# Norms as one operation, score products ahead of the maxima's transposes, and expert rows scattered in the expert stage

## The diff under test

- y_d gets a row for each token and choice, with the tokens in order. Each expert block's 128 result rows are scattered there by an indirect DMA on POOL (goal_i), in the expert stage, in place of the plain store on SyncE. POOL issues six gathers first and then alternates gather and scatter.
- Rows that no expert writes have to hold zeros: ACT's queue writes 4 MB of zeros to y_d in the first attention, from the end of the weights' tile wh, and the splits of the last four chunks of the weights wait for them. Row 0 of xn_d is zero as well.
- Routing gives the token numbers a sign for the second choice, and three more vector operations make goal_i's parts ahead of the blocks' numbers.
- In place of two indirect fetches for each tile, SyncE loads each batch's rows in one plain DMA of 512 KB, both choices.
- norm2, and norm3 of all batches but the last, become one activation with scale and bias; POOL multiplies the negated mean by the inverse deviation for it.
- In scores_by_key the three products that need no maxima go first; then, at the first half, the maxima's transposes, and then the products with nmT.

```diff
-        xn_d = nc.dram_tensor("xn_d", [B * S, D], F32).ap()
-        y_d = nc.dram_tensor("y_d", [BLOCKS * P, D], F32).ap()
+        xn_d = nc.dram_tensor("xn_d", [1 + B * S, D], F32).ap()
+        y_d = nc.dram_tensor("y_d", [Y_ROWS, D], F32).ap()
...
-        pos_i = sb("pos_i", [P, 2 * TILES], I32)
+        unit = sb("unit", [P, 2])
         slot_i = sb("slot_i", [P, BLOCKS], I32)
+        goal_i = sb("goal_i", [P, BLOCKS], I32)
...
+        spare = sb("spare", [P, 2], F32, rt)
+        second = sb("second", [P, BLOCKS], F32, rt)
+        unused = sb("unused", [P, BLOCKS], F32, rt)
...
-        yg = sb("yg", [P, 2, U, 2, D])
+        yg = sb("yg", [P, 2, 2, U, D])
...
+        AHEAD, ZERO_LOADS = 6, 1 + 2 * TILES * D // ZEROS
...
@@ -418,29 +427,20 @@
             for dst, src in ((wq1_sb, wq1), (bq1_sb, bq1), (wo1_sb, wo1)):
                 sp.dma_start(dst[:], src).then_inc(l1_in, 16)
             sp.dma_start(bo1_sb[:], bo1.partition_broadcast(2)).then_inc(l1_in, 16)
-            xn_b = xn_d.rearrange("(b p u) n -> b p (u n)", p=P, u=U)
-
-            def load_xz(b):
+            xn_b = xn_d[1:, :].rearrange("(b p u) n -> b p (u n)", p=P, u=U)
+
+            sp.wait_ge(y_kept, 1)
+            for b in range(B):
                 wait(sp, xz_used, b)
-                sp.dma_start(xz[:], xn_b[b if isinstance(b, int) else bass.ds(b, 1)]).then_inc(xz_in, 16)
-
-            def store_y(i):
-                for k in range(2):
-                    if live(i, k, 0):
-                        wait(sp, y_kept, 2 * i + k + 1)
-                        rows = cols(2 * i + k, P)
-                        sp.dma_start(y_d[rows, :], y_sb[:, k, :]).then_inc(y_stored[k], 16)
-
-            store_y(0)
-            load_xz(0)
-            with sp.Fori(1, B) as i:
-                store_y(i)
-                load_xz(i)
-            with sp.Fori(B, PAIRS - 1) as i:
-                store_y(i)
-            store_y(PAIRS - 1)
+                sp.dma_start(xz[:], xn_b[b]).then_inc(xz_in, 16)
             sp.wait_ge(y_done, BLOCKS)
             sp.dma_start(bf_sb[:], bf.partition_broadcast(3)).then_inc(bf_in, 16)
+            for k in range(2):
+                sp.wait_ge(y_stored[k], 16 * ((BLOCKS + 1 - k) // 2))
+            y_b = y_d[1:1 + 2 * TILES * P, :].rearrange("(k b p u) n -> b p k (u n)", k=2, p=P, u=U)
+            for b in range(B):
+                wait(sp, x2_ok, 2 * (b - 1))
+                sp.dma_start(yg[:, b % 2].rearrange("p k u n -> p k (u n)"), y_b[b]).then_inc(y_here[b % 2], 16)
             out_b = out.rearrange("(b p u) n -> p b (u n)", p=P, u=U)
 
             for b in range(B):
...
             pool.memset(ones[:], 1.0).then_inc(set_up, 1)
+            pool.memset(wh[:, E_FFN * WE - ZEROS:].bitcast(F32), 0.0).then_inc(zero_ok, 1)
             pool.wait_ge(set_up, 1)
 
             own = Chain(pool, pool_own, pool_tick)
...
@@ -515,23 +518,37 @@
                 pool.indirect_dma_start(xg[:, n % 2, :], None, xn_d, bass.IndirectOffsetOnAxis(
                     ap=slot_i[:, n:n + 1], axis=0)).then_inc(gathered[n % 2], 16)
 
+            def scatter(n):
+
+                pool.wait_ge(y_kept, n + 1)
+                pool.indirect_dma_start(y_d, bass.IndirectOffsetOnAxis(ap=goal_i[:, n:n + 1], axis=0),
+                                        y_sb[:, n % 2, :], None).then_inc(y_stored[n % 2], 16)
+
+            for n in range(AHEAD):
+                gather(n)
+            pool.wait_ge(goals_kept, 1)
+            pool.wait_ge(zeroed, 16 * ZERO_LOADS)
             for n in range(BLOCKS):
-                gather(n)
-            def fetch(b, u):
-
-                wait(pool, x2_ok, 2 * (b - 2) + u + 1)
-                for k in range(2):
-                    t = (2 * b + u) + k * TILES
-                    pool.indirect_dma_start(yg[:, b % 2, u, k, :], None, y_d, bass.IndirectOffsetOnAxis(
-                        ap=pos_i[:, t:t + 1], axis=0)).then_inc(y_here[b % 2][u], 16)
+                if n + AHEAD < BLOCKS:
+                    gather(n + AHEAD)
+                scatter(n)
+
+            def inverse(rstd_t, var_t, less_t, out_sem):
+
+                own.mark(pool.tensor_tensor(rstd_t, var_t, half[:], ALU.pow))
+                own.settle()
+                pool.tensor_tensor(less_t, less_t, rstd_t, ALU.mult).then_inc(out_sem, 1)
 
             def root2(b):
                 pool.wait_ge(var2_ok, b + 1)
-                pool.tensor_tensor(rstd2[:, b % 2, :], var2[:, b % 2, :], half[:], ALU.pow).then_inc(rstd2_ok, 1)
+                inverse(rstd2[:, b % 2, :], var2[:, b % 2, :], less2[:, b % 2, :], rstd2_ok)
 
             def root3(b):
                 pool.wait_ge(var3_ok, b + 1)
-                pool.tensor_tensor(rstd3[:, b % 2, :], var3[:, b % 2, :], half[:], ALU.pow).then_inc(rstd3_ok, 1)
+                if b < B - 1:
+                    inverse(rstd3[:, b % 2, :], var3[:, b % 2, :], less3[:, b % 2, :], rstd3_ok)
+                else:
+                    pool.tensor_tensor(rstd3[:, b % 2, :], var3[:, b % 2, :], half[:], ALU.pow).then_inc(rstd3_ok, 1)
 
             def split_keys(b):
 
@@ -551,12 +568,7 @@
             pool.memset(vnow[:, :, :, DK + 1:2 * DK], 0.0)
             pool.memset(vnow[:, :, :, DK:DK + 1], 1.0)
             values_of(0)
-            for k in range(2):
-                pool.wait_ge(y_stored[k], 16 * ((BLOCKS + 1 - k) // 2))
             for t in range(B + 4):
-                if t < B:
-                    for u in range(U):
-                        fetch(t, u)
                 if 0 < t - 1 < B:
                     values_of(t - 1)
...
                 act.wait_ge(chunk_in[j // PER_LOAD], 16)
+                if j >= CHUNKS - ZEROS // CHUNK:
+                    act.wait_ge(zeroed, 16 * ZERO_LOADS)
                 c = cols(j, CHUNK)
                 nc.scalar.activation(wh[:, c], wl[:, c].bitcast(F32), ACT.Copy).then_inc(split_h, 1)
 
@@ -635,7 +649,17 @@
                     for j in itertools.islice(pieces, 1):
                         high(j)
 
+            def clear_y():
+
+                act.wait_ge(zero_ok, 1)
+                act.dma_start(xn_d[0:1, :], wh[0:1, E_FFN * WE - D:].bitcast(F32)).then_inc(zeroed, 16)
+                y_p = y_d[1:1 + 2 * TILES * P, :].rearrange("(p r) n -> p (r n)", p=P)
+                for c in range(0, 2 * TILES * D, ZEROS):
+                    act.dma_start(y_p[:, c:c + ZEROS], wh[:, E_FFN * WE - ZEROS:].bitcast(F32)).then_inc(zeroed, 16)
+
             for t in range(B + 9):
+                if t == B - 1:
+                    clear_y()
                 if t < B:
                     copy_kt0(t)
                 high_next(t, 0)
...
-            nc.scalar.activation(token16[:].rearrange("p t k -> p (t k)"), token[:], ACT.Copy).then_inc(iota_ok, 1)
+
+            for k in range(2):
+                ins = nc.scalar.activation(token16[:, cols(k, TILES // 2), :].rearrange("p t k -> p (t k)"),
+                                           token[:, cols(k, TILES)], ACT.Identity, scale=1.0 - 2 * k, bias=unit[:, k:k + 1])
+            ins.then_inc(iota_ok, 1)
 
...
@@ -716,21 +744,12 @@
                 pair(i)
 
 
-            def centre2(b):
-
-                act.wait_ge(var2_ok, b + 1)
-                wait(act, xt_done, b - 1)
-                for u in range(U):
-                    ins = nc.scalar.activation(xq2[:, b % 2, u, :], x_sb[:, cols(2 * b + u, D)], ACT.Identity,
-                                               bias=less2[:, b % 2, u:u + 1])
-                ins.then_inc(xc2_ok, 1)
-
             def norm2(b):
                 act.wait_ge(rstd2_ok, b + 1)
-                act.wait_ge(xc2_ok, b + 1)
-                for u in range(U):
-                    ins = nc.scalar.activation(xq2[:, b % 2, u, :], xq2[:, b % 2, u, :], ACT.Copy,
-                                               scale=rstd2[:, b % 2, u:u + 1])
+                wait(act, xt_done, b - 1)
+                for u in range(U):
+                    ins = nc.scalar.activation(xq2[:, b % 2, u, :], x_sb[:, cols(2 * b + u, D)], ACT.Identity,
+                                               scale=rstd2[:, b % 2, u:u + 1], bias=less2[:, b % 2, u:u + 1])
                 ins.then_inc(xn2_ok, 1)
 
             def copy_xT2(b):
...
-                    act.wait_ge(xc3_ok, b + 1)
-                else:
-                    act.wait_ge(xc3_last, U)
-                    act.wait_ge(rowmax_ok, 1)
                 for u in range(U):
                     t = cols(2 * b + u, D)
-                    ins = nc.scalar.activation(xn_sb[:, t], xn_sb[:, t], ACT.Copy, scale=rstd3[:, b % 2, u:u + 1])
+                    ins = nc.scalar.activation(xn_sb[:, t], x_sb[:, t], ACT.Identity, scale=rstd3[:, b % 2, u:u + 1],
+                                               bias=less3[:, b % 2, u:u + 1])
+                ins.then_inc(xn3_ok, 1)
+
+            def centre_last():
+                act.wait_ge(var3_ok, B)
+                for u in range(U):
```

(110 more changed lines are left out.)

## What the kernel has to compute

```python
x = x + tanh(g_xattn[0]) * L0_xattn(layernorm(x), ctx, ctx)      # one head, 256 wide
x = x + tanh(g_ffn[0]) * L0_ffn(layernorm(x))
x = x + tanh(g_xattn[1]) * L1_xattn(layernorm(x), ctx, ctx)      # the second attention
x = x + tanh(g_ffn[1]) * L1_ffn(layernorm(x))                    # fp8 linear layer, one scale for all of x

def L0_ffn(x):                       # 8 experts of 256 -> 512 -> 256, 4 zero experts, top 2
    logits = einsum('btd,ed->bte', x, gate_w) + expert_bias
    topk_logits, topk_idx = top_k(logits, 2)
    w = einsum('btk,btke->bte', softmax(topk_logits), one_hot(topk_idx, 12))
    h = silu(einsum('btd,efd->btef', x, w1))
    y = einsum('btef,edf->bted', h, w2)
    return einsum('bte,bted->btd', w[..., :8], y) + sum(w[..., 8:])[..., None] * x

def L1_xattn(q, k, v):               # 16 heads of 16
    qh, kh, vh = (heads(a @ W + b) for a, W, b in ((q, Wq, bq), (k, Wk, bk), (v, Wv, bv)))
    attn = softmax(einsum('bhqd,bhkd->bhqk', qh, kh) / 4)
    return concat(einsum('bhqk,bhkd->bhqd', attn, vh)) @ Wo + bo
```

## The kernel as it stood

| | |
|---|---|
| time, median of 3 runs | 410.57 us (410.47 to 412.54) |
| profiled execution: time, span | 407.96 us, 405.9 us |
| mean granted TensorE clock | 0.926 |
| busy shares | PE 84%, DVE 65%, ACT 59%, POOL 36% |
| experts, first transposition of xg to last y_sb | 90.99 to 233.97 us |
| PE idle at the stage's end | 235.14 to 248.28 us, granted clock 0.56 of full in the slice from 240 to 255 us |
| second attention, one pass: start of centre2 between the copies of vT, in the chain of waits | 272.43, 286.30, 300.27, 314.15, 328.13, 342.00 us |
| last batch: nmT, exponentials, vT, centre3 in the chain of waits | 363.13, 364.83, 370.32, 370.92 us |

### Profiler output for the unedited kernel

How to read it: one execution, slowest core, us unless ns; L and a number is a source line. 1 busy time by engine, 2 the same in 40 slices (tenths; PEclk the granted TensorE clock), 3 DMA queues, 4 the chain that set the end, 5 groups by cost and what they waited for, 6 DMA issues and landing times.

```text
span 405.9 us, 9166 instructions
## 1 busy us (share of the span) xinstructions
PE 339.5 (84%) x2925; PEld 267.2 (66%) x2926; DVE 265.2 (65%) x668; ACT 238.4 (59%) x487; POOL 145.6 (36%) x189
## 2 busy tenths in 40 slices
PE   1989999757999999999999914689899999977295
PEld 1768887635888888888888803457666666654152
DVE  1649878965456555555445544849888987683796
ACT  2397987403555555555555403466888878746585
POOL 4297689213222222222221088550553422000000
PEclk9999999977999999999999985689999999999755
DMA  7997112201233333323232123110201100000004
GB/s 188 330 421 287 54 52 80 79 26 39 93 103 103 118 113 92 104 78 74 69 78 65 49 80 94 53 53 2 54 27 29 54 2 2 2 2 2 0 30 176
DMA packets 17639, 34.04 MB, mean 84 GB/s; under 512 B 3877, under 2 KB 9530, under 8 KB 16586
## 3 DMA queue, kind: packets, MB, share of 16 engines
q1 hardware_dynamic: 13146, 23.47, 16.3%
q0 software_dynamic: 3600, 9.53, 9.0%
q10 hardware_dynamic: 864, 0.66, 0.5%
HBM read 24.34 MB, written 9.31 MB: 83 GB/s over the span
## 4 chain that ended last, share of the span: by engine, by line
PE 69%; ACT 11%; DVE 7%; issue 6%; DMA 4%; POOL 3%; SPq 1%; ACTq 0%; DVEq 0%; POOLq 0%
PE two L1622 14%; PE two L1738 5%; PE two L1702 5%; PE two L1610 5%; PE two L1611 5%; PE two L1612 5%; PE two L1641 4%; PE two L1792 4%; DMA wl<-in_wmoe 2%; PE two L1718 2%; PE two L1632 2%; POOL yg L525 2%; ACT vT L772 2%; PE two L1479 2%; PE two L1459 1%
## 5 line engine op out<-in xcount | busy, mean ns | idle before, releaser
L515 POOL DMA_INDIRECT xg<-xn_d,slot_i x39 | 37.2, 954 | 106.9 <-PE two L1632 92.8
L1140 DVE SCALAR_TENSOR_TENSOR gate<-th,two 128x512 f32<-128x512 f32 x39 | 26.8, 687 | 42.8 <-ACT th L685 42.8
L1610 PE MATMUL two<-wh,gh 128*128 x156 | 47.3, 303 | 0.3
L685 ACT ACTIVATE th<-two 128x512 f32<-128x512 f32 x39 | 23.3, 599 | 35.8 <-PE two L1622 35.8
L1611 PE MATMUL two<-wl,gh 128*128 x156 | 44.0, 282 | 0.0
L1612 PE MATMUL two<-wh,gl 128*128 x156 | 44.0, 282 | 0.0
L1223 DVE TENSOR_REDUCE nm<-two 128x8 f32<-128x960 f32 x32 | 35.5, 1151 | 12.1 <-PE two L1718 11.9
L1641 PE MATMUL two<-ident,gate 128*128 128x128 f32 x156 | 41.8, 271 | 0.3 <-DVE gate L1140 0.3
L488 POOL TENSOR_TENSOR wl<-wl,wh 128x512 fp32r<-128x512 f32 x28 | 35.2, 1278 | 7.6 <-ACT wh L628 7.6
L1622 PE MATMUL two<-wl,xh 128*128 x78 | 37.8, 485 | 0.0
L1622 PE MATMUL two<-wh,xl 128*128 x78 | 37.7, 483 | 0.0
(11 more groups left out here) (243 smaller groups left out, 891.1 us busy)
## 6 DMA issues: line engine op xcount, KB each, us to landing
wl<-in_wmoe SPq DMA_DIRECT2D x8, 1024.0 KB, 15.3
y_d<-y_sb SPq DMA_DIRECT2D x39, 128.0 KB, 1.7
xn_d<-xq SPq DMA_DIRECT2D x8, 256.0 KB, 2.0
xz<-xn_d SPq DMA_DIRECT2D x8, 256.0 KB, 2.7
out_x<-of SPq DMA_DIRECT2D x8, 256.0 KB, 2.0
x_sb<-in_x SPq DMA_DIRECT2D x1, 1024.0 KB, 8.1
x_sb<-in_x SPq DMA_DIRECT2D x1, 768.0 KB, 4.8
xg<-xn_d,slot_i POOLq DMA_INDIRECT x39, 3.2
```

What stands on the lines that cost most here:

```text
L515: pool.indirect_dma_start(xg[:, n % 2, :], None, xn_d, bass.IndirectOffsetOnAxis(ap=slot_i[:, n:n + 1], axis=0)).then_inc(gathered[n % 2], 16)
L1140: dve.scalar_tensor_tensor(gate[:, k, :], th[:], 1.0, bank[2 + k][:], ALU.add, ALU.mult).then_inc(gate_ok, 1)
L1610: pe.matmul(dst, gh[:, k, a], wh[:, bass.ds(w, D)], start=c == 0, stop=False)
```

## Measured

About level: a run takes 0.42% more time than it did.

The changed kernel takes 411.82 us (median, 408.12 to 416.31) against 411.17 us (406.25 to 414.93) for the kernel before: ratio 1.0042, 95% interval 1.0021 to 1.0062. It is slower by 0.4%, clear of its interval, and not faster by 1.0%. Its profiled execution took 411.77 us with a span of 409.6 us, 3.7 us longer than the span of the profiled execution before.

The account below looks back on a forecast made before the run. The prediction took the kernel as one chain of stages, with the expert stage bound by TensorE. Its terms, 1.5 + 2.7 + 0.5 - 0.5, gave a 4.2 us gain, so 406.4 us, range 401.5 to 410.0.

Parts of the forecast that it names:

- The expert stage unchanged by the scatters: Expert stage, bound by TensorE: POOL idles enough that a scatter costing about a gather fits into a block's 3.6 us; no change.
- The rival that scatters hold each block by 0.25 us: Expert stage: scatters queued before gathers, or their descriptor work, cost 10 us over 39 blocks, about 415 us; slower had 0.09.
- A gain of 1.5 us at the experts' end: Last y tile to norm2: one scatter (3.2 us) and one plain load (3.5 us) start norm2 near 246; gain 1.5 us.
- centre2 holds the transposes of the values back by 0.5 us: Second attention, each pass: removing centre2, 0.92 us between the two vT copies, brings the values' transposes forward by about 0.5 us.
- Products that go ahead fill the wait for the maxima, for 0.45 us less a pass: Second attention: products ahead keep centre2's gain from the maxima's wait; 0.45 us a pass, six passes, 2.7 us.
- 0.5 us less in the last batch: Last batch: centre3 (0.8 us) leaves the chain, less 0.3 us for the later nmT; gain 0.5 us.
- 0.5 us for new vector operations ahead of the experts: Ahead of the experts: three new vector operations before the block numbers are kept cost 0.5 us.
- The zeros cost nothing: First attention: the 4 MB of zeros go beside the weights' loads, with nothing charged.

## Review

### Why the prediction was wrong

**The main cause.** The new order of the score products by key, ahead of the transposes of the maxima, made the second attention slower and took back the gains of the other two parts. With the old order put back into the changed kernel, it took 407.28 us, ratio to the kernel before 0.9906 (0.9871 to 0.9941), where the whole change has 1.0042. The new order alone made the kernel before slower by 1.0% (1.0039 to 1.0162). The scatter alone gave 0.9928, the norms alone 0.9957. So two of the three parts gained, the norms (0.9915 to 0.9998) by a margin that only just clears its interval, and the third lost more than they won.

**The expert stage unchanged by the scatters: right.** From the first xh to the last y_sb it was 141.94 us before and 141.81 us after. POOL issued 39 scatters of 0.99 us beside the gathers and still idled. The rival that scatters hold each block by 0.25 us, 10 us in all, fell with that; by the prediction's own numbers it led to 416 us and not to about 415 us.

**A gain of 1.5 us at the experts' end: right in kind, too small.** The prediction put one scatter and one plain load in place of the stores and fetches; its terms add up to norm2 at 245.9 us and a gain of 1.4 us. From the last y_sb to norm2 it took 13.65 us before and 11.12 us after, a gain of 2.5 us. The scatter was taken as a gather's 3.2 us; it landed in 2.41 us, and the load took 3.34 us where 3.5 us were put down. The Trainium skill, page "DMA: Bandwidth & Descriptors", section "Anatomy of one DMA — SWDGE (gpsimd) path", gives a fit of a fixed 2.0 us and the bytes at 436 GB/s; for this scatter of 128 KB that is 2.3 us, an estimate by that page, and the trace agrees. For the gathers of the same 128 KB it does not: they took 3.0 to 3.2 us at the median. With the scatter alone the gain was 3.0 us; the one-operation norms give back 0.4 to 0.5 us, since the inverse deviation and a product on POOL now stand ahead of all work on ACT.

**centre2 holds the transposes of the values back by 0.5 us: wrong, it held them back by nothing.** The chain of waits before named centre2, which takes 0.92 us between the two copies of vT. The timeline of the kernel before shows what the second copy waited for as well:

```profile
311.72 1.94 ACT L767 ACTIVATE pT<-two 120x1024 f32<-120x1024 f32 x2 [1.25 <-PE two L1738]
...
313.76 1.07 PE L1756 MATMUL two<-pT,vnow 120*32 120x256 f32 x16
...
314.02 0.92 ACT L724 ACTIVATE xq<-x_sb,less 128x256 f32<-128x256 f32 x2
...
314.90 0.60 ACT L772 ACTIVATE vT<-two 128x512 f32<-128x512 f32 x1
```

The products of the values (L1756) end at 314.83, and the copy started at 314.90. Two conditions fell together, and the chain can name only one. With centre2 removed alone, the copy started 3.18 us after the exponentials, as before, and ACT idled in centre2's place. The passes were 13.97 us at the mean against 13.92 us, and all that the norms gained in the trace was in the last batch, 0.8 us.

**Products that go ahead fill the wait for the maxima, for 0.45 us less a pass: wrong, 0.4 us more.** This is the step that turned the sign. The prediction had the 0.5 us of centre2 kept by these products, less a little for a later nmT. With the gain from centre2 gone there was no wait for the maxima to fill. One pass of the kernel before at this place, from the queries to the second half's products:

```profile
318.35 1.99 PE L1702 MATMUL two<-xT,wq_sb 128*128 128x256 f32 x8 [0.25 <-ACT xT L739]
...
319.99 0.19 DVE L1233 TENSOR_TENSOR nmx<-nm,nmx 128x32 f32<-128x32 f32 x1
...
320.23 0.44 PE L1695 MATMUL two<-ident,nmx 128*128 128x128 f32 x2
...
320.71 0.38 ACT L761 ACTIVATE nmT<-two 128x256 fp32r<-128x256 f32 x1 [0.76 <-PE two L1695]
...
321.14 0.51 PE L1738 MATMUL two<-qh,know 32*120 32x256 f32 x8 [0.47 <-ACT nmT L761]
...
322.51 1.99 PE L1792 MATMUL two<-wo_sb,oT 128*128 128x256 f32 x8
...
324.44 0.50 PE L1738 MATMUL two<-qh,know 32*120 32x256 f32 x8
```

The maxima were ready at 320.18 and TensorE free at 320.23. What TensorE did wait for was ACT's copy of nmT, 0.9 us from the transposes to the next product. The change left that wait whole and put 0.91 us of products ahead of it. A product needed nmT at the end of either order, so the serial sum is the same but for a second break: 2.28 us from the transposes to the projection before, 2.47 us from the first product to the projection after (308.95 to 311.42). nmT starts 3.31 us after the queries' start (307.02 to 310.33), where it was 2.36 us in the kernel before; the prediction had put this at 0.3 us, and it is 0.95 us. Then ACT adds its part: norm3, the copy of q and the exponentials stand behind nmT in ACT's order, so the second half's products, which need the first exponential's buffer, start 2.05 us after the projection's start and not 1.93 us. With the new order alone, where norm3 behind nmT is still two operations, this stayed at 1.93 us; so the 0.12 us come of the late nmT and the longer operation together. Against the changed kernel with the old order put back the sum closes: from the queries to the projection 4.40 and 4.05 us, on to the second half's products 2.05 and 1.93 us, together 0.47 us. Passes 2 to 6 took 14.32 us on average after and 13.87 us with the old order put back, 0.45 us less; the new order alone took them from 13.92 to 14.23 us.

The counter-test moved one thing in the changed kernel: with the transposes ahead of all products, and the products behind them while ACT copies nmT, the pass fell to 13.34 us and the kernel to 401.32 us, ratio 0.9812 (0.9754 to 0.9870). So the split of the products costs nothing that matters; the place of the transposes does. The Trainium skill, page "Perfetto Trace Analysis", section "Optimization Strategy", says to find the gaps on the engine, then the semaphore that it waits on, and to make that dependency start sooner or complete faster. By that rule the transposes, which start the exchange that TensorE waits for, belong in front and not behind the products, and the runs agree.

**0.5 us less in the last batch: wrong, 0.3 us more.** The prediction took centre3's 0.8 us off the chain and added 0.3 us for the later nmT. From the start of the last queries to the addition of the last attention it was 30.24 us before (346.21 to 376.45) and 30.52 us after (350.05 to 380.57). With the norms alone it was 29.45 us and with the old order put back 29.44 us. So centre3 was worth its 0.8 us, and the new order took 1.1 us.

**The clock's share.** The new order costs more than its passes. From norm2 to the last pair of exponentials it is 124.88 us in the changed kernel and 119.23 us with the old order: 5.65 us, of which passes 2 to 6 hold 2.2 us and the last one 0.5 us. Ahead of the first nmT it is 1.8 us, with the products at the lower clock in front of it, and the first pass is 1.6 us longer: there the granted clock fell once more, to 0.56 and 0.58 for 4 us in the changed kernel and to 0.67 and 0.50 with the new order alone; in none of the five traces with another order did it fall there. The last pair of exponentials follows its nmT 0.45 us sooner, the remainder. That the order causes this fall is not shown: no run set the clock apart from the order. These seven traces speak for it at this spot, but with the old order and the scatter alone the clock fell at another, to 0.60 and 0.55 from 364 to 368 us in the last batch, so such a fall does not need the new order. The longer pass does not hang on it: passes 2 to 6 ran at a granted clock of 1.00.

**0.5 us for new vector operations ahead of the experts: near.** The way from the first attention's last exponential to the first xh is 30.66 to 30.75 us in the four kernels that have them and 30.30 to 30.39 us in the three without: 0.3 to 0.4 us.

**The zeros cost nothing: not contradicted.** The profiled span of the first attention is 2.5 us longer after than before, 48.28 against 45.80 us, but the clock stood at 0.62 and 0.52 in the two stretches from 24 to 28 us. It fell near there in three of the seven traces, one of them of the norms alone, which writes no zeros, and stayed up in two that write them. Where it stayed up the stage took 45.0 to 46.1 us, with or without zeros.

### What to carry to other kernels

Before work is put ahead of a short exchange between two engines, ask what the wait is for: if the input is ready in time and the answer is what is late, the request has to go first and the filler behind it. A link of the chain of waits is worth only the distance to the condition that comes second, so read in the timeline when each of the others was met. And an engine that takes its work in order passes a late small copy on to all that stands behind it.

### What the runs showed of the hardware

TensorE's granted clock can fall again within about 5 us of having risen, at a spot where TensorE had been busy 0.77 us of 2 us. The first pass, which holds this spot, grew by 1.6 us and the later ones by 0.45 us, so the fall costs some 1.2 us there, an estimate from these two. In another kernel the same low share (0.78 us of 2 us) was followed by no fall. Undisturbed stretches show 0.50 or 1.00 and the others a mixture. The Trainium skill, page "TensorE: Matmul & The Clock Gate", section "What's actually happening", says that only two levels occur, 1.2 and 2.4 GHz; by that rule 0.50 and 1.00 are these two, and the rows agree.

A scatter of 128 rows of 1 KB by an indirect DMA occupied POOL for 0.99 us, and the last one of the stage landed 2.41 us after its start; a gather of the same size occupied it for 0.95 to 0.97 us and landed in 3.0 to 3.2 us at the median. A plain load of 512 KB took 3.1 to 3.4 us at the end of the experts.
